# Cross attention moved among the first six scan units, its value loads to ScalarE's queue, and the bonus products to GpSimd

## The diff under test

The scores of the back chunk come one scan unit earlier on TensorE and DVE, and the turned attention and the first attend product stand before the last reduction on TensorE. The reciprocals of the softmax sums and GpSimd's attention products come earlier too. The two loads of the folded values are issued from ScalarE's queue between its exponentials, instead of from SyncE's queue behind the last repeat load. The two bonus products (values times the summed r, k and bonus) go from DVE, behind the scan, to GpSimd, among its products, and DVE's two sums are split.

```diff
--- before.py
+++ after.py
@@ -380,9 +380,6 @@
                     ship(6)
                     load_matrix(0, range(1, 3))
                     ship(7)
-                if cross_now:
-                    for half in range(2):
-                        load_v(k, back[0], half)
                 if ahead and back:
                     sp.wait_ge(*read_out("front", k, "wo", 1))
                     load_x(*ahead)
@@ -733,38 +730,41 @@
                     k_turn(k)
                 if scan:
                     f_bonus(n)
+                if cross_now:
+                    k_scores(k, 0, 0)
+                if scan:
                     f_reduce(n, range(0, 1))
                 if cross_now:
-                    k_scores(k, 0, 0)
+                    k_scores(k, 1, 0)
                 if scan:
                     f_reduce(n, range(1, 2))
                 if quantize_now:
                     fold(4)
                 if cross_now:
-                    k_scores(k, 1, 0)
+                    k_scores(k, 0, 1)
                 if scan:
                     f_reduce(n, range(2, 3))
                 if cross_now:
-                    k_scores(k, 0, 1)
+                    k_scores(k, 1, 1)
                 if scan:
                     f_reduce(n, range(3, 4))
                 if quantize_now:
                     fold(5)
-                if cross_now:
-                    k_scores(k, 1, 1)
                 if scan:
                     f_reduce(n, range(4, 6))
+                if cross_now:
+                    k_attn_turned(k, 0)
                 if quantize_now:
                     fold(6)
                 if scan:
-                    f_reduce(n, range(6, 8))
-                if cross_now:
-                    k_attn_turned(k, 0)
-                if quantize_now:
-                    fold(7)
+                    f_reduce(n, range(6, 7))
                 if cross_now:
                     k_attn_turned(k, 1)
                     k_attend(k, 0)
+                if scan:
+                    f_reduce(n, range(7, 8))
+                if quantize_now:
+                    fold(7)
                 if scan:
                     f_var(n)
                 if cross_now:
@@ -1002,6 +1002,10 @@
                                  bias=mx[:, q, h:h + 1], accum_out=sm[:, i, head:head + 1])
                     last.then_inc(job.freed, 1)
 
+            def load_v(n, b, k):
+                act.wait_ge(*filled("back", n, "sc", 1, k))
+                nc.scalar.dma_start(gv[:, k, :, :], vd[b, :, 4 * k:4 * k + 4, :]).then_inc(s[f"v_in{k}"], 16)
+
             def k_attn_turned(n, i):
                 for k in range(2):
                     job = use("back", n, "at", i, k)
@@ -1076,9 +1080,12 @@
                 if scan:
                     f_bonus(n)
                 if cross_now:
-                    k_exp(k, SCORES)
-                if cross_now:
-                    k_attn_turned(k, 0)
+                    k_exp(k, SCORES[0:2])
+                    load_v(k, back[0], 0)
+                    k_exp(k, SCORES[2:4])
+                    load_v(k, back[0], 1)
+                    for i in range(CT):
+                        k_attn_turned(k, i)
                 if quantize_now:
                     for pair in range(4, 7):
                         fold(pair)
@@ -1086,8 +1093,6 @@
                     f_square(n)
                 if quantize_now:
                     fold(7)
-                if cross_now:
-                    k_attn_turned(k, 1)
                 if ahead:
                     deviation(p, sf, "f", 1, 0)
                 if scan:
@@ -1375,20 +1380,13 @@
                     if h == 0:
                         v.tensor_reduce(carry[:, u, :], S[:, :, C:C + 1], AX.X, ALU.add).then_inc(s["carried"], 1)
 
-            def f_sums(n):
-                ve.wait_ge(s["kv_ready"], 8 * n + 8)
-                ve.wait_ge(*read_out("front", n, "rkb"))
-                for m in range(2):
-                    v.tensor_tensor(vT[:, 2 * m:2 * m + 2, :], vT[:, 2 * m:2 * m + 2, :],
-                                    rk_sum[:, C * m:C * m + C].unsqueeze(1).to_broadcast([P, 2, C]), ALU.mult
-                                    ).then_inc(s["bt_done"], 1)
-                for m in range(2):
-                    ve.wait_ge(s["bt_done"], 2 * n + m + 1)
-                    job = use("front", n, "red", m)
-                    ve.wait_ge(job.full, job.before + 1)
-                    ps, free = job.bank, job.freed
-                    o = vT[:, 2 * m:2 * m + 2, :].rearrange("p a t -> p (a t)")
-                    v.tensor_tensor(o, o, ps[:], ALU.add).then_inc(free, 1)
+            def f_sums(n, m):
+                ve.wait_ge(s["bt_done"], 2 * n + m + 1)
+                job = use("front", n, "red", m)
+                ve.wait_ge(job.full, job.before + 1)
+                ps, free = job.bank, job.freed
+                o = vT[:, 2 * m:2 * m + 2, :].rearrange("p a t -> p (a t)")
+                v.tensor_tensor(o, o, ps[:], ALU.add).then_inc(free, 1)
 
             def f_scaled(n):
                 ve.wait_ge(*read_out("front", n, "var"))
@@ -1512,37 +1510,38 @@
                     hk = back[1]
                 if scan:
                     b, h = scan
-                    f_scan(n, b, h, range(1, 3))
+                    f_scan(n, b, h, range(1, 2))
                 if cross_now:
                     k_scores(k, 0, 0)
                 if scan:
+                    f_scan(n, b, h, range(2, 3))
+                if cross_now:
+                    k_scores(k, 1, 0)
+                if scan:
                     f_scan(n, b, h, range(3, 4))
                 if quantize_now:
                     fold(4)
                 if cross_now:
-                    k_scores(k, 1, 0)
+                    k_scores(k, 0, 1)
                 if scan:
                     f_scan(n, b, h, range(4, 5))
                 if cross_now:
-                    k_scores(k, 0, 1)
+                    k_scores(k, 1, 1)
+                    k_sums(k, 0)
                 if scan:
                     f_scan(n, b, h, range(5, 6))
                 if quantize_now:
                     fold(5)
                 if cross_now:
-                    k_scores(k, 1, 1)
+                    k_sums(k, 1)
                 if scan:
                     f_scan(n, b, h, range(6, 7))
-                if cross_now:
-                    k_sums(k, 0)
-                if scan:
+                    f_sums(n, 0)
                     f_scan(n, b, h, range(7, 8))
                 if quantize_now:
                     fold(6)
-                if cross_now:
-                    k_sums(k, 1)
-                if scan:
-                    f_sums(n)
+                if scan:
+                    f_sums(n, 1)
                 if quantize_now:
                     fold(7)
                 if ahead:
@@ -1700,6 +1699,12 @@
                     g.tensor_tensor(vrep[u % 2], vrep[u % 2], kT[:, m, :].unsqueeze(1).to_broadcast([P, 4, C]), ALU.mult
                                     ).then_inc(s["kv_ready"], 1)
 
+            def f_bonus(n, m):
+                gp.wait_ge(*read_out("front", n, "rkb"))
+                g.tensor_tensor(vT[:, 2 * m:2 * m + 2, :], vT[:, 2 * m:2 * m + 2, :],
+                                rk_sum[:, C * m:C * m + C].unsqueeze(1).to_broadcast([P, 2, C]), ALU.mult
+                                ).then_inc(s["bt_done"], 1)
+
             def f_gated(n):
                 for m in range(2):
                     gp.wait_ge(s["gna_done"], KC * n + 2 * m + 2)
@@ -1719,10 +1724,17 @@
                 cross_now = scan and back
                 cross_last = scan and not ahead
                 if scan:
-                    f_products(n, range(0, 8))
-                if cross_now:
-                    for i in range(CT):
-                        k_attn(k, i)
+                    f_products(n, range(0, 6))
+                if cross_now:
+                    k_attn(k, 0)
+                if scan:
+                    f_bonus(n, 0)
+                    f_products(n, range(6, 7))
+                if cross_now:
+                    k_attn(k, 1)
+                if scan:
+                    f_products(n, range(7, 8))
+                    f_bonus(n, 1)
                 if scan:
                     f_gated(n)
                 if ahead:
```

## The computation

```python
# linear attention, 32 heads, 8 keys and 16 values a head
def step(S, inp):
    rt, kt, vt, dt = inp
    kv = kt[..., :, None] * vt[..., None, :]
    ot = jnp.einsum('bhk,bhkv->bhv', rt, S + bonus[None, :, :, None] * kv)
    return (S * dt[..., :, None] + kv, ot)
_, o = jax.lax.scan(step, S0, (r_t, k_t, v_t, decay))
on = (o - mean) * jax.lax.rsqrt(var + EPS) * gn_w + gn_b
o = on * (gh * jax.nn.sigmoid(gh))
x = x + o.reshape(Bn, Ln, DV) @ Wo
...
# cross attention, 16 heads; the kernel folds its weights with the context
scores = jnp.einsum('bhsr,bhlr->bhsl', q_r, k_r)
attn = jax.nn.softmax(scores, axis=-1)
ctx_c = jnp.einsum('bhsl,bld->bhsd', attn, kv_rope)
...
# feed-forward part with 8-bit activations and ternary weights
intermediate = jax.nn.silu(bitlinear(x, w_gate)) * bitlinear(x, w_up)
x = x + h_bitlinear(intermediate, w_down)
```

## Baseline

| what | before |
|---|---|
| time, median of 3 (lowest to highest) | 1578.92 us (1578.44 to 1581.57) |
| the profiled execution's own time | 1579.82 us |
| its span in the trace | 1577.8 us |
| PE busy | 1149.0 us, 73% |
| DVE busy | 932.4 us, 59% |
| ACT busy | 551.0 us, 35% |
| POOL busy | 301.0 us, 19% |
| chain that ended last, by engine | PE 37%, DVE 22%, DMA 11%, issue 9%, SPq 8%, ACT 7%, POOL 5% |

### One profiled run, no edit

How to read it: one execution, slowest core, us unless ns; L and a number is a source line. 1 busy time by engine, 2 the same in 40 slices (tenths; PEclk the granted TensorE clock), 3 DMA queues, 4 the chain that set the end, 5 groups by cost and what they waited for, 6 DMA issues and landing times.

```text
span 1577.8 us, 15341 instructions
## 1 busy us (share of the span) xinstructions
PE 1149.0 (73%) x4982; PEld 687.2 (44%) x4982; DVE 932.4 (59%) x1443; ACT 551.0 (35%) x1240; POOL 301.0 (19%) x184
## 2 busy tenths in 40 slices
PE   6792664264598858885988598859885988586765
PEld 3461332252246524652466246524662466244433
DVE  4422533557767576757575757575757575664454
ACT  2110111351334333433343334333433443335342
POOL 0112110112411231124112411241124112401000
PEclk9985877686799979997999799979997999798877
DMA  6535635343510451036104510361036103511000
GB/s 275 180 115 142 163 114 183 125 163 51 120 54 1 69 119 54 1 56 133 54 1 59 129 54 1 56 133 54 1 51 136 54 1 54 120 54 54 14 0 14
DMA packets 63609, 126.66 MB, mean 80 GB/s; under 512 B 5408, under 2 KB 38432, under 8 KB 59040
## 3 DMA queue, kind: packets, MB, share of 16 engines
q1 hardware_dynamic: 63520, 125.57, 31.0%
HBM read 71.02 MB, written 20.97 MB: 58 GB/s over the span
## 4 chain that ended last, share of the span: by engine, by line
PE 37%; DVE 22%; DMA 11%; issue 9%; SPq 8%; ACT 7%; POOL 5%; DVEq 0%; POOLq 0%; ACTq 0%
PE bank L424 22%; DMA work<-work 7%; DVE work L1364 5%; POOL work L1700 4%; PE bank L692 4%; SPq L357 4%; DMA wf<-in_pairs 3%; DVE work L1481 3%; SPq L330 3%; DVE work L1480 2%; PE bank L520 2%; PE bank L683 2%; PE bank L636 2%; ACT work L895 2%; DMA work<-in_ffn 1%
## 5 line engine op out<-in xcount | busy, mean ns | idle before, releaser
L424 PE MATMUL bank<-work,wp 128*128 128x256 f32 (+2 forms) x1024 | 247.7, 397 | 32.4 <-DVE work L1317 17.9
L1364 DVE TENSOR_TENSOR_SCAN work<-bank,work 128x256 f32<-128x256 f32 x256 | 171.3, 733 | 137.3 <-POOL work L1700 128.5
L424 PE MATMUL bank<-gv,work 128*128 128x512 f32 x512 | 249.8, 639 | 0.1
L424 PEld LDWEIGHTS bank<-work,wp 128*128 128x128 f32 (+2 forms) x1024 | 188.0, 188 | 87.0 <-issue 46.7
L1700 POOL TENSOR_TENSOR work<-work 128x1024 f32<-128x1024 f32 x64 | 151.2, 2363 | 390.1 <-DMA work<-work 390.1
L424 PE MATMUL bank<-wf,work 128*128 128x512 bf16 (+1 forms) x800 | 198.1, 401 | 11.8 <-issue 4.5
L578 PE MATMUL bank<-work,wp 128*32 128x256 f32 x512 | 53.9, 507 | 191.3 <-DVE work L1372 191.3
L424 PEld LDWEIGHTS bank<-gv,work 128*128 128x128 f32 x512 | 102.0, 206 | 127.7 <-issue 124.8
L1692 POOL TENSOR_TENSOR work<-work 128x512 f32<-128x512 f32 x64 | 75.4, 1199 | 400.2 <-DVE work L1317 400.2
L1001 ACT ACTIVATE work<-bank,st 128x64 f32<-128x64 f32 x256 | 76.1, 328 | 194.7 <-DVE st L1416 194.7
L424 PEld LDWEIGHTS bank<-wf,work 128*128 128x128 bf16 (+1 forms) x800 | 82.0, 106 | 121.7 <-issue 26.4
(11 more groups left out here) (136 smaller groups left out, 1508.2 us busy)
## 6 DMA issues: line engine op xcount, KB each, us to landing
work<-work SPq DMA_DIRECT2D x256, 128.0 KB, 4.2
gv<-g_scratch SPq DMA_DIRECT2D x16, 1024.0 KB, 7.8
gv<-v_scratch SPq DMA_DIRECT2D x16, 1024.0 KB, 7.9
wf<-in_pairs SPq DMA_DIRECT2D x8, 1792.0 KB, 17.6
v_scratch<-wf SPq DMA_DIRECT2D x32, 256.0 KB
g_scratch<-gv SPq DMA_DIRECT2D x8, 1024.0 KB, 16.0
work<-in_ffn SPq DMA_DIRECT2D x6, 1088.0 KB, 5.1
work<-in_ffn SPq DMA_DIRECT2D x3, 1920.0 KB, 6.9
```

Source lines behind the costliest of these rows:

```text
L424: last = mm(dst, l, r, start=(n == 0), stop=(n == len(pairs_) - 1), **kw)
L1364: last = v.tensor_tensor_scan(S[:, vv, 1:C + 1], decay.bank[:, C * m:C * m + C], vrep[u % 2][:, vv, :], S[:, vv, 0:1], ALU.mult, ALU.add)
```

## A guess before measuring

It took two bounds per turn: DVE's scan waiting on GpSimd and repeat DMAs, then serial TensorE work. Up to 9 us gained, less load delay and a late attend product, left about 5, 37 us in seven turns: 1542 us, range 1522 to 1562.

## On the chip

Slower: a run takes 2.6% more time than it did.

The change made the kernel slower: 1620.33 us (median of 4, 1619.14 to 1622.79) against 1579.6 us before in the same comparison, a ratio of 1.0258 with a 95% interval of 1.0246 to 1.0271. The profiled execution of the changed kernel took 1619.14 us and its span is 1617.0 us, 39.2 us longer than before.

A forecast was written before the change was run, and what follows sets the result against it.

The forecast's parts named there:

- the price of that meeting: Value loads among the scan's repeat loads: about 4 us each, counted as 2 us of delay to the last unit.
- The step from the last reduction to the variance: TensorE's tail: only DVE's sum and ScalarE's square remain, 1.5 us where it was 10.6; up to 9 us a turn.
- The 37 us forecast: Whole kernel: gain left after both losses, about 5 us a turn, 37 us in seven turns.
- The second term: TensorE at scan end: first attend product ends some 2 us after the last scan, holding the last reduction back.
- the two terms: Losses taken from the turn's gain: 2 us of load delay to the last unit, some 2 us before the last reduction.
- what the tail gains is kept by the stage behind it: Stage after the tail is bound by TensorE, 78.97 us busy of 87.00, so whatever the tail gains is kept.
- A way to a slower end: Loads delay scan by whole 4 us each, attend product 14 us at lower clock: 1586 us; chance of slower 0.09.

## Review

### Why the prediction was wrong

The main cause is that the two value loads, issued among the repeat loads that the scan waits for, hold those repeats back. With the loads cut to 64 bytes a partition and all else changed as it is, the kernel took 1549.5 us, 71 us less than the 1620.3 of the change; with the loads alone moved in the kernel before, it took 1648.5 us, 68 us more than before.

- The step that failed is the price of that meeting. The prediction counted 2 us of delay to the last unit, out of about 4 us for each load, from the 8.4 us that two loads took side by side. In the turn at about 870 us the end of the scan came 8.0 us late: 4.2 us at the unit that met the first load and 6 us more at the one that met the second, less about 2 us that the last unit had to spare. The time that the loads take when they are issued together behind the scan's repeats was no measure of what they cost the repeats. Each unit's repeats are issued when the scan two units back is done, so even and odd units form two interleaved chains. Both delays fall on the same chain, the even one, and so they add up.
- The size depends on how the bytes come, and not only on their number. The same 2 MB for a turn cost 71 us as two transfers with packets of 8 KB, 46 us as two with packets of 2 KB (1595.1 less 1549.5), 33 us as eight transfers with 8 KB and 9 us as eight with 2 KB. The repeats come in packets of 1 KB.
- The Trainium skill, "DMA: Bandwidth & Descriptors", section "Issuing engines are not separate DMA queues", says that transfers started by different engines run on the same 16 DMA engines and interleave. The traces agree: with the loads alone moved to ScalarE's queue, the wait of the turn's last product for repeats from SyncE's queue rose from 4.61 us to 11.26. The same page, section "Queues, rings and completion order", has each DMA engine take turns between queues packet by packet, where a packet is about 9 to 17 descriptors. What the profile counts as packets, 144 for one load of 8 KB a partition or 9 for each of 16 engines, cannot simply be taken for those. Shorter turns could be behind the gain from cutting, 37 to 38 us, and behind that from smaller pieces, 24 to 25 us, but no run here shows where an engine takes its turns.
- The step from the last reduction to the variance was sized rightly: the prediction put 1.5 us in place of 10.6, and the trace has 1.54. Without the loads' bytes the new order gained 31 us against the kernel before. The 37 us forecast had 2 us of delay by the loads in each turn; without that term its sum is 7 us a turn, about 49 us, so the rest was forecast too high. In the turn read without the loads' bytes the tail ended 5.4 us sooner behind the turn's first product than before, and the stage behind it gave 1.3 us of that back.
- The second term, that the first attend product would end 2 us behind the last scan and so hold the last reduction back, was too small: 5.5 us in the changed kernel and 3.4 us without the loads' bytes (the last multiply ended at 887.88 us, the reduction began at 891.23). The prediction's own start near 895 us and 7.03 us of work end at 902.0, already 3.3 us behind the last multiply of before (898.75). On TensorE the second half of the transposes and the first attend product stand behind the reduction of the scan's last unit but one, so if that unit is late they are late too: the attend product started 57.0 us behind the turn's first product, where 895 us is 47.2 and the kernel without the loads' bytes has 47.5. The prediction added the two terms as if they were free of each other.
- That what the tail gains is kept by the stage behind it held only in part, as that stage was not constant: 85.3 us with a granted TensorE clock of 0.98 before, 86.6 with 0.96 without the loads' bytes, and 88.1 with 0.94 in the changed kernel. The output projection at its start ran part of its products at the lower clock and took 8.84 us in both of the latter, in place of 7.15. With the loads put back on SyncE's queue it took 7.15 us again, so the new order alone does not do it; why the clock changed there stays open.
- A way to a slower end was named, both loads delaying the scan by their whole 4 us and the first attend product at the lower clock throughout, 14 us, but priced at 1 us a turn, 1586 us. Its first half came, and larger, with 8.0 us; its second did not, as the attend product took 7.44 us.

### What to carry to other kernels

A load that is moved early into a stretch whose chain waits for small transfers can be paid for by that chain, even on another queue, as it was here; its price is read from the wait of the chain's next unit and not from the load's own time to landing. If it has to be there, cutting it and making its packets small is worth a try: here the same bytes cost 9 us instead of 71. A change that is several moves at once is best taken apart by the bytes first: a load that keeps its waits and loses its bytes shows in one run what the order of work is worth.

### What the runs showed of the hardware

Both the size of the packets and the cutting of a 1 MB transfer counted where the value loads met 1 KB packets of another queue. In the kernel's time the two savings add nearly exactly: packets of 2 KB instead of 8 KB saved 25 us in one transfer and 24 in four, and four transfers instead of one saved 38 us and 37. Why the cutting helps is open: the four transfers are issued one behind the other over about 3.4 us (885.43 to 888.81 us in the run with 8 KB packets), so fewer of their bytes may lie beside one unit's repeats, but that was not tried by itself.

TensorE had been idle for 10.07 us before the reduction at 921.85 us in the changed kernel. Windows of after over that reduction and the transposes, the first attend product, and the output projection (columns: busy time by engine, granted clock, DMA share, GB/s):

```profile
921.80:924.60 2.80, 2.75 (x16) 1.94 (x17) 2.69 (x7) 0.58 (x1) 1.42 (x2) 0.50 0.00 0
924.60:932.00 7.40, 7.40 (x20) 3.03 (x18) 1.95 (x4) 1.13 (x3) 0.00 (x0) 0.94 0.00 0
...
945.00:953.90 8.90, 8.88 (x20) 3.84 (x21) 4.49 (x17) 4.63 (x7) 0.00 (x0) 0.81 0.63 231
```

Behind the idle stretch the granted clock is 0.50, the lower level of 1.2 GHz, and with the attend product it rises towards the upper, 2.4 GHz: 0.94 on the mean. The last reduction of before followed 5.87 us of idle time and began at 0.50 too, so the lower clock there is not new. The lower clock in the output projection is new. It began 1.99 us behind the product ahead of it in both kernels, at 945.02 us in after, and ran at 0.81, where the windows of before have 1.00:

```profile
920.80:928.00 7.20, 7.15 (x16) 2.95 (x16) 3.68 (x16) 4.63 (x7) 0.00 (x0) 1.00 0.74 282
```

So the clock of the stage behind was lower in the changed kernel with the same work in that stage; what lowered it stays open.
